# A selective scan in a 12-layer fp32 kernel: its input products moved from GpSimd to TensorE, and its chain of small operations reordered

## The edit

The inputs `u` are made by TensorE, straight into PSUM, where the scan reads them: `dt*x` is transposed (64 steps on the partitions), B is laid out on diagonals (`apart[t, n, t'] = B[t, n]` where `t = t'`), and their product is `u[channel, n, t']`, two products of 512 columns for a chunk. C is set on diagonals too and spread by a matrix of ones, in two products; the 32 products against identity columns go. VectorE sets B apart, GpSimd sets C apart; GpSimd also makes `x*D`, and no `u` any more. The projection that gave all 48 columns is split in two (16 rows for dt; B and C with the steps on partitions), and the chain to dt runs ahead of the second half of the z projection. ScalarE takes the absolute value that VectorE made, and calls Exp once on a scratch column behind Ln. The pieces are spread anew: TensorE does 2 of them ahead of the transposes, then 1, 4 and 15; VectorE's part of the keys gets a list of its own (`KEYS`), and it and GpSimd go less far by the end of the layer. A scratch tile of the experts shares another's memory, and the transposes of the rows use other PSUM banks.

```diff
-    BESIDE = (4, 6, 7, 9, 11, 16, 21, 26, 30)
+    BESIDE = (4, 6, 7, 11, 26, 30)
+    KEYS = (5, 6, 8, 11, 14, 17, 20, 23)
...
+    def u_banks(self, c):
+
+        return slice(4, 6) if c % 2 == 0 else slice(0, 2)
+
     def tensor(self, pe):
-        nc, env, ps, IC = self.nc, self.env, self.env.ps, self.IC
+        nc, env, ps, IC, N = self.nc, self.env, self.env.ps, self.IC, self.STATES
+        pieces = env.latent_keys.tensor_pieces
         env.norm.tensor(pe, self.n)
         env.stream.ready(pe, self.unit)
         w_in = env.stream.unit(self.unit, 0, (KD, 2 * self.INNER))
         w_x = env.stream.unit(self.unit + 1, 0, (IC, self.R))
         w_out = env.stream.unit(self.unit + 1, IC * self.R, (IC, D))
         w_dt = env.stream.unit(self.unit + 1, IC * (self.R + D), (self.INNER,))
-        for part in range(2):
-            for o in range(IC):
+
+        def up(part, blocks):
+            for o in blocks:
                 last = project(nc, ps[:, 1 + part, o * S:(o + 1) * S],
                                lambda k: w_in[:, k, (IC * part + o) * P:(IC * part + o + 1) * P], KD,
                                lambda k: env.hT[:, k, :])
-            last.then_inc(self.up_done, 1)
-        env.latent_keys.tensor_pieces(pe, self.BESIDE[1])
+            if blocks.stop == IC:
+                last.then_inc(self.up_done, 1)
+
+        up(0, range(IC))
         env.stream.ready(pe, self.unit + 1)
         pe.wait_ge(self.x_ready, 1)
-        project(nc, ps[0:self.R, 3, 0:S], lambda k: w_x[:, k, :], IC, lambda k: self.xT[:, k, :])\
-            .then_inc(self.dbc_done, 1)
-        env.latent_keys.tensor_pieces(pe, self.BESIDE[2])
-        pe.wait_ge(self.dbc_ready, 1)
-
+        project(nc, ps[0:self.RANK, 3, 0:S], lambda k: w_x[:, k, 0:self.RANK], IC, lambda k: self.xT[:, k, :])\
+            .then_inc(self.low_done, 1)
+        project(nc, ps[0:S, 5, 0:2 * N], lambda k: self.xT[:, k, :], IC, lambda k: w_x[:, k, self.RANK:])\
+            .then_inc(self.bc_done, 1)
+        up(1, range(IC // 2))
+        pe.wait_ge(self.low_ready, 1)
+        for c in range(IC):
+            last = nc.tensor.matmul(ps[:, 4, c * S:(c + 1) * S], w_dt[0:self.RANK, c * P:(c + 1) * P], self.low[:],
+                                    start=True, stop=True)
+        last.then_inc(self.dt_done, 1)
+        up(1, range(IC // 2, IC))
+        pieces(pe, self.BESIDE[1])
+
+        pe.wait_ge(self.bc_ready, 1)
+        pe.wait_ge(self.dtx_ready, 1)
+        for c in range(IC):
+            last = nc.tensor.transpose(ps[0:S, 5, c * P:(c + 1) * P], self.dtx[:, c, :], env.ident[:])
+        last.then_inc(self.dtx_turned, 1)
+        pe.wait_ge(self.B_apart, 1)
+        pe.wait_ge(self.dtxT_ready, 1)
+
+        def u(c):
+            banks = self.u_banks(c)
+            for half in range(2):
+                last = nc.tensor.matmul(ps[:, banks.start + half, :], self.dtxT[:, c, :],
+                                        self.apart[:, 0, 8 * half:8 * half + 8].rearrange("p n t -> p (n t)"),
+                                        start=True, stop=True)
+            last.then_inc(self.u_done, 1)
+
+        u(0)
+        pe.wait_ge(self.C_apart, 1)
         pe.wait_ge(self.zb_ready, 1)
-        for c in range(IC):
-            last = nc.tensor.matmul(ps[:, 2, c * S:(c + 1) * S], w_dt[0:self.RANK, c * P:(c + 1) * P],
-                                    self.dbc[0:self.RANK, :], start=True, stop=True)
-        last.then_inc(self.dt_done, 1)
-        env.latent_keys.tensor_pieces(pe, self.BESIDE[3])
-
-        for m in range(4):
-            if m == 2:
-
-                pe.wait_ge(self.mag_ready, 1)
-            for n in range(8):
-                row = self.RANK + 8 * m + n
-                last = nc.tensor.matmul(ps[:, (4, 5, 2, 3)[m], n * S:(n + 1) * S],
-                                        env.ident[0:self.R, row:row + 1].broadcast_to([self.R, P]), self.dbc[:],
-                                        start=True, stop=True)
-            if m % 2 == 1:
-                last.then_inc(self.spread_done, 1)
-        env.latent_keys.tensor_pieces(pe, self.BESIDE[7])
+        for half in range(2):
+            last = nc.tensor.matmul(ps[:, 2 + half, :], env.ones[0:S, :],
+                                    self.apart[:, 1, 8 * half:8 * half + 8].rearrange("p n t -> p (n t)"), start=True, stop=True)
+        last.then_inc(self.C_done, 1)
+        u(1)
+        for c in range(2, IC):
+            pieces(pe, self.BESIDE[c])
+            pe.wait_ge(self.scanned, c - 1)
+            u(c)
+        pieces(pe, self.BESIDE[4])
         pe.wait_ge(self.y_ready, 1)
         project(nc, ps[0:S, 1, 0:D], lambda c: self.y[:, c, :], IC, lambda c: w_out[:, c, :]).then_inc(self.out_done, 1)
-        env.latent_keys.tensor_pieces(pe, self.BESIDE[8])
+        pieces(pe, self.BESIDE[5])
 
     def scalar(self, act, step):
         nc, env, ps, IC = self.nc, self.env, self.env.ps, self.IC
+        pieces = env.latent_keys.scalar_pieces
         act.wait_ge(env.params_in, 32)
         nc.scalar.activation(self.A[:], env.par("A_log", IC, self.STATES), ACT.Exp).then_inc(self.A_exp, 1)
-        env.latent_keys.scalar_pieces(act, self.BESIDE[0])
-        env.latent_keys.scalar_pieces(act, self.BESIDE[2])
-        act.wait_ge(self.mag_ready, 1)
+        pieces(act, self.BESIDE[0])
+        act.wait_ge(self.raw_ready, 1)
+        step(nc.scalar.activation(self.mag[:], self.raw[:], ACT.Abs))
         step(nc.scalar.activation(self.mag[:], self.mag[:], ACT.Exp, scale=-1.0))
         nc.scalar.activation(self.mag[:], self.mag[:], ACT.Ln, bias=env.one[:]).then_inc(self.ln_ready, 1)
-        env.latent_keys.scalar_pieces(act, self.BESIDE[3])
-        act.wait_ge(self.spread_done, 1)
-        nc.scalar.copy(self.B[:].rearrange("p n t -> p (n t)"), ps[:, 4:6, :].rearrange("p b n -> p (b n)"))\
-            .then_inc(self.B_ready, 1)
+        nc.scalar.activation(self.warm[:], env.one[:], ACT.Exp)
+        act.wait_ge(self.dtx_turned, 1)
+        nc.scalar.copy(self.dtxT[:].rearrange("p c n -> p (c n)"), ps[0:S, 5, :]).then_inc(self.dtxT_ready, 1)
 
         act.wait_ge(self.zeros_ready, 1)
         for c in range(IC):
             act.wait_ge(self.logs_ready, c + 1)
             part = self.dA[:, c % 2, :, 1:]
             nc.scalar.activation(part, part, ACT.Exp).then_inc(self.dA_ready, 1)
-
-            if c > 0:
-                env.latent_keys.scalar_pieces(act, self.BESIDE[3 + c])
+            if c == 1 or c == 2:
+                pieces(act, self.BESIDE[1 + c])
         act.wait_ge(self.zb_ready, 1)
         nc.scalar.activation(self.zb[:], self.zb[:], ACT.Silu).then_inc(self.z_ready, 1)
-        env.latent_keys.scalar_pieces(act, self.BESIDE[7])
-        env.latent_keys.scalar_pieces(act, self.BESIDE[8])
+        pieces(act, self.BESIDE[5])
 
     def gpsimd(self, pool, step):
         nc, env, IC = self.nc, self.env, self.IC
-        shape = [P, self.STATES, S]
+        pieces = env.latent_keys.gpsimd_pieces
         env.norm.root(pool)
         nc.gpsimd.memset(self.dA[:, :, :, 0:1].rearrange("p c n o -> p (c n) o"), 0.0).then_inc(self.zeros_ready, 1)
-        env.latent_keys.gpsimd_pieces(pool, 4)
-        env.latent_keys.gpsimd_pieces(pool, self.BESIDE[3])
-        pool.wait_ge(self.dtx_ready, 1)
-        pool.wait_ge(self.B_ready, 1)
-
-        pool.wait_ge(self.u_ready, 1)
-        for c in range(1, IC):
-
-            wait(pool, self.scanned, c - 1)
-            nc.gpsimd.tensor_tensor(self.u[:, c % 2], self.dtx[:, c, :].unsqueeze(1).broadcast_to(shape), self.B[:], ALU.mult)\
-                .then_inc(self.u_ready, 1)
-
-            if c > 1:
-                env.latent_keys.gpsimd_pieces(pool, self.BESIDE[2 + c])
-        env.latent_keys.gpsimd_pieces(pool, self.BESIDE[7])
+        pieces(pool, self.BESIDE[0])
+        pool.wait_ge(self.bc_ready, 1)
+        self.set_apart(nc.gpsimd, 1).then_inc(self.C_apart, 1)
+        pool.wait_ge(self.delta_ready, 1)
+        nc.gpsimd.tensor_tensor(self.y[:], self.xT[:], env.par("D", IC).unsqueeze(2).broadcast_to([P, IC, S]), ALU.mult)\
+            .then_inc(self.skip_ready, 1)
+        pieces(pool, self.KEYS[6])
+
+    def set_apart(self, engine, which):
+
+        shape = [S, self.STATES, S]
+        return engine.tensor_tensor(self.apart[:, which], self.env.ident[0:S, 0:S].unsqueeze(1).broadcast_to(shape),
+                                    self.bc[:, which, :].unsqueeze(2).broadcast_to(shape), ALU.mult)
 
     def logs(self, c):
...
         dve.wait_ge(self.up_done, 1)
         nc.vector.tensor_tensor(self.xT[:], chunks(ps[:, 1, 0:IC * S]), wide(b_in[:, 0:IC]), ALU.add)\
             .then_inc(self.x_ready, 1)
+        dve.wait_ge(self.low_done, 1)
+        nc.vector.tensor_scalar(self.low[:], ps[0:self.RANK, 3, 0:S], env.par("b_x", 1)[0:self.RANK], None, ALU.add)\
+            .then_inc(self.low_ready, 1)
+        dve.wait_ge(self.bc_done, 1)
```

(67 more changed lines are left out.)

## The program it belongs to

```python
u_inner = u @ W_in.T + b_in                    # u: (64, 256) -> (64, 1024)
x, z = jnp.split(u_inner, 2, axis=-1)          # 512 each
dbc = x @ W_x.T + b_x                          # 48 columns: 16 low, 16 B, 16 C
delta_raw, B_ssm, C_ssm = dbc[..., :16], dbc[..., 16:32], dbc[..., 32:]
delta = jax.nn.softplus(delta_raw @ W_dt.T + b_dt)
A = -jnp.exp(A_log)                            # (512, 16)
def step(h, xs):
    dt_t, x_t, Bt, Ct = xs
    h = h * jnp.exp(dt_t[..., None] * A) + x_t[..., None] * (dt_t[..., None] * Bt[:, None, :])
    return (h, jnp.einsum('bdn,bn->bd', h, Ct))
y = scan(step)                                 # over 64 steps
y = (y + x * D) * (z * jax.nn.sigmoid(z))
out = y @ W_out.T + b_out                      # then a residual; a mixture of 8 experts follows
```

## The kernel as it stood

| | before |
|---|---|
| time, median of 3 runs | 474.96 us (474.15 to 476.07) |
| the profiled execution's own time | 471.08 us |
| its span, slowest core | 469.3 us |
| TensorE busy | 404.8 us (86%) |
| VectorE, ScalarE, GpSimd busy | 209.2, 164.6, 90.8 us |
| 50 to 80 us of the span: TensorE busy in 30.0 | 27.8 us, VectorE 14.5, GpSimd 12.7 |
| 80 to 110 us: TensorE busy in 30.0 | 23.1 us, VectorE 28.9, GpSimd 23.5 |
| TensorE's granted clock, 75 to 80 us, 80 to 85 us, 85 to 90 us | 0.50, 0.58, 1.00 |

### Its profile

The page is one execution under the profiler, slowest core; times in us unless marked ns, Lnnn a source line. Parts: engine busy times, 40 slices in busy tenths (PEclk is TensorE's granted clock), DMA queues, the critical chain, the costliest instruction groups (busy, mean ns, idle before and its releaser), DMA issues. The chain is left out here.

```text
span 469.3 us, 7057 instructions; the slowest of 8 cores (465.2 to 469.3 us)
## 1 busy us (share of the span) xinstructions
PE 404.8 (86%) x2914; PEld 263.2 (56%) x2914; DVE 209.2 (45%) x413; ACT 164.6 (35%) x279; POOL 90.8 (19%) x74
## 2 busy tenths in 40 slices
PE   2966699959999888989969879979887998998996
PEld 1655699848646565847735533436634674364353
DVE  0269438995612035455424675232214543365610
ACT  0347235554722234565321521130123541233211
POOL 0015336789330208400000000000000001210000
PEclk9979776998999999999996999999799998999999
DMA  7995220101999994600029999962200002690730
GB/s 216 318 316 191 91 89 1 45 1 51 229 374 334 344 341 133 223 0 2 3 98 292 364 318 324 305 209 91 89 0 1 1 1 91 202 304 34 237 99 6
DMA packets 12192, 74.77 MB, mean 159 GB/s; under 512 B 1408, under 2 KB 1792, under 8 KB 4608
## 3 DMA queue, kind: packets, MB, share of 16 engines
q1 hardware_dynamic: 12016, 74.19, 49.3%
q10 hardware_dynamic: 144, 0.13, 0.3%
HBM read 74.25 MB, written 0.07 MB: 158 GB/s over the span
## 5 line engine op out<-in xcount | busy, mean ns | idle before, releaser
L193 POOL TENSOR_TENSOR ln_rstd<-ln_mv,half_less 64x1 f32<-64x1 f32 x15 | 8.2, 545 | 247.4 <-DVE ln_mv L186 247.4
L140 PE MATMUL psum<-lk_weights_high,lk_xnT_part 128*128 128x256 f32 x128 | 40.5, 317 | 2.8 <-ACT lat_v L1006 2.4
L1025 POOL TENSOR_TENSOR lk_roots<-lk_sizes,half_less 128x8 f32<-128x8 f32 x16 | 30.3, 1892 | 46.4 <-DVE lk_sizes L1041 46.4
L141 PE MATMUL psum<-lk_weights_part,lk_xnT_part 128*128 128x256 f32 x128 | 38.3, 299 | 0.0
L142 PE MATMUL psum<-lk_weights_high,ctxT_part 128*128 128x256 f32 x128 | 38.1, 298 | 0.0
L151 PE MATMUL psum<-weight_ring,hT 128*64 128x512 f32 (+1 forms) x148 | 33.5, 579 | 0.4 <-DVE hT L210 0.4
L140 PEld LDWEIGHTS psum<-lk_weights_high,lk_xnT_part 128*128 128x128 f32 x128 | 26.5, 207 | 6.4 <-ACT lat_v L1006 3.9
L141 PEld LDWEIGHTS psum<-lk_weights_part,lk_xnT_part 128*128 128x128 f32 x128 | 26.7, 208 | 0.0
L142 PEld LDWEIGHTS psum<-lk_weights_high,ctxT_part 128*128 128x128 f32 x128 | 26.5, 207 | 0.0
L159 PE MATMUL psum<-consts 128*128 128x512 f32 x46 | 24.7, 662 | 2.0 <-PEq L2715 2.0
L993 ACT COPY lk_xn<-psum 128x512 f32<-128x512 f32 x16 | 9.3, 584 | 34.4 <-PE psum L142 34.4
(11 more groups left out here) (447 smaller groups left out, 834.6 us busy)
## 6 DMA issues: line engine op xcount, KB each, us to landing
weight_ring<-in_stream SPq DMA_DIRECT2D x41, 1024.0 KB, 12.8
more_weights<-in_stream SPq DMA_DIRECT2D x11, 1024.0 KB, 10.1
params<-in_params SPq DMA_DIRECT2D x2, 1202.0 KB, 20.4
weight_ring<-in_stream SPq DMA_DIRECT2D x4, 512.0 KB, 11.3
lk_weights<-in_latent_weights SPq DMA_DIRECT2D x4, 512.0 KB, 13.6
moe_b<-in_b SPq DMA_DIRECT2D x2, 768.0 KB, 11.1
more_weights<-in_stream SPq DMA_DIRECT2D x2, 768.0 KB, 8.7
ctxT<-in_ctxT SPq DMA_DIRECT2D x2, 512.0 KB, 8.1
```

What stands on the lines that cost most here:

```text
L140: nc.tensor.matmul(out, sh, mh, start=(k == 0), stop=False)
L141: nc.tensor.matmul(out, sh, ml, start=False, stop=False)
L1025: nc.gpsimd.tensor_tensor(roots, sizes, env.half_less[:].broadcast_to(shape), ALU.pow).then_inc(self.rooted, 1)
```

## Measured

The kernel now needs 1.5% less time.

| | before | after |
|---|---|---|
| time, median | 475.51 us (474.15 to 476.87, 4 runs) | 466.69 us (465.42 to 467.66, 4 runs) |
| ratio to before, 95% interval | | 0.985 (0.980 to 0.989) |
| the profiled execution's own time | 471.08 us | 467.66 us |
| its span: slowest core, mean of 8 | 469.3, 467.5 us | 465.8, 462.1 us |
| TensorE busy | 404.8 us | 399.5 us |

The medians differ by 8.8 us (5.1 to 9.4 by the interval). The two profiled executions differ by 5.4 us in the mean of their cores and by 3.5 us in the slowest; the profiled execution of before took 471.08 us, 3.1 less than the fastest of its timed runs. The traces explain 5.4 us; what is left of the medians' difference no trace here shows.

The account below looks back on a forecast made before the run. The scan layer was taken as bound by TensorE up to the first scan, then VectorE. Output projection 5.5 us sooner plus 2.4 us at the next norm gave 8 us, counted as 7 for the clock: 468.0 us, range 463.0 to 473.0.

Parts of the forecast that it names:

- The dt chain ahead of z and two pieces before the transposes bring the first scan 8 us sooner: Front of the scan layer: dt x x ready at about 63 us instead of 73.8, first scan near 70, 8 us earlier.
- TensorE's sum stays about even: TensorE's total work: 20 new records at 0.5 us each, and the transposes, replace 10.55 us of spreads.
- The first scan drops from 4.43 to about 2.3 us: First scan on VectorE: 4.43 us beside GpSimd's product should become the last scan's 2.29, a gain of 2 us.
- The 15 pieces ahead of the output projection bind the later rounds to TensorE, and 4 to 5 us are given back: Later scan rounds: VectorE's reductions wait for 15 TensorE pieces, costing 4 to 5 us; output projection starts 5.5 us sooner.
- The next norm no longer waits 3.14 us for GpSimd: 2.4 us: Next layer's norm: GpSimd stands less far behind, so the wait falls from 3.14 to about 0.7 us, gaining 2.4 us.
- The clock may dip in the denser stretch: TensorE's clock in the denser stretch: a possible dip, for which the sum of 8 us was counted as 7.

## Review

### Why the time fell, and where the prediction was right and wrong

**The main cause.** The first scan starts 6.8 us sooner behind h, the normalized input of the layer (22.4 us against 29.2, means of 8 cores), and the later rounds do not give it back. The scan layer is 5.4 us shorter (64.0 against 69.4 us), the spans 5.4 us (462.1 against 467.5), the median time 8.8 us with an interval that begins at 5.1. The start comes sooner because the chain to dt x x no longer stands behind half of the z projection and three pieces, and because the transposes and two products of 512 columns on TensorE replace the spreads of B, its copy and a VectorE product between dt x x and the scan. Neither part alone shortened the layer by more than half a microsecond in the mean. Means of 8 cores in us, the first column from the copy of h's transposes (h itself took 0.4 to 2.6 us by chance):

| kernel | to the first scan | first scan to the end of the last | scan layer |
|---|---|---|---|
| before | 26.2 | 27.2 | 69.4 |
| new order and pieces, old products | 23.7 | 31.9 | 73.4 |
| new products, old order | 26.8 | 29.6 | 74.1 |
| the same, TensorE's gaps filled | 25.1 | 26.2 | 68.9 |
| the changed kernel | 19.6 | 26.8 | 64.0 |
| the same, GpSimd's products put back unused | 19.6 | 31.8 | 69.3 |

- The new order of the queues without the move of u to TensorE made the layer 3 to 4 us longer than before. On the core read closely dt x x was ready 16.3 us behind h, but the spreads of B, its copy and VectorE's product then held the first scan until 26.8; and the part of the scans became 3 to 5.5 us longer, by two more reductions of keys and by small VectorE operations that took up to 1.6 instead of 0.17 us beside GpSimd.
- The new products in the old order took 74.1 us for the layer. With TensorE's gaps filled it was 68.9 us (67.8 to 68.1 on the three cores whose clock did not fall there), and the time was that of before (1.003, 0.996 to 1.010).
- With three unused GpSimd products put back into the changed kernel the layer took 69.3 us. That this is nearly what before took is chance: there the same products doubled the first scan (4.43 us) and left the small operations of the keys at 0.17 us, here they left the scans at 2.29 us and stretched the small operations to as much as 2.33.

**Direction, time and range.** The time fell, as forecast, by 1.5% (interval 1.1 to 2.0%), and 466.69 us lies in the range of 463 to 473 around 468.0. Part of that is luck. The 7 us forecast were 5.5 by the layer's output, 2.4 by the next norm and about 1 less for the clock; the traces show 5.4, nothing and no dip. That the median time fell by 8.8 us, 3.4 more than the traces, came from nothing in the sum.

**"The dt chain ahead of z and two pieces before the transposes bring the first scan 8 us sooner": right in kind, 1.2 us too much.** The order is the larger part: with it undone the first scan came 29.7 us behind h, 27.4 with TensorE's gaps filled. Two steps inside it missed and partly cancelled. The chain to dt x x was put at 63 us of the span, 13.9 us behind h; it took 17.2 (mean; 18.0 on core 1). From there to the first scan 7 us were put, and it took 5.2. TensorE did the chain's small products at a granted clock of 0.50, from 55 to 70 us of core 1; how much of the 3.3 us that is, no run separates. The next rows show it for the changed kernel, core 1 (stretch, length, busy us and count of TensorE, its weight loads, VectorE, ScalarE, GpSimd, then granted clock and DMA):

```profile
60.00:65.00 5.00, 5.00 (x30) 4.62 (x30) 0.45 (x2) 0.00 (x0) 1.89 (x1) 0.50 0.00 0
65.00:70.00 5.00, 5.00 (x24) 4.88 (x24) 2.71 (x6) 3.67 (x5) 0.35 (x1) 0.50 0.24 62
75.00:80.00 5.00, 5.00 (x21) 2.72 (x20) 4.92 (x5) 1.73 (x5) 0.57 (x1) 1.00 0.00 0
```

**"TensorE's sum stays about even": right by the rows.** u and C take five times 1.9 us and the transposes 0.6, in place of 10.55 us of spreads.

**"The first scan drops from 4.43 to about 2.3 us": right, 2.29.** No GpSimd operation ran beside it any more. Whether u in PSUM would have been enough, with a GpSimd product beside the scan, no run shows: with products put back, only the last 0.53 us of it had one beside it. For a smaller pair of operations the traces do show what the move changed. GpSimd's power operation on 128x8 began inside the second scan both before (core 0, the first two rows) and after (core 1); with u in SBUF it took 3.55 us and ended behind the scan, with u in PSUM 1.64, as without a scan:

```profile
87.95 2.29 DVE L595 TENSOR_TENSOR_SCAN ssm_state<-ssm_dA,ssm_u 128x1024 f32<-128x1024 f32 x1
88.12 3.55 POOL L1025 TENSOR_TENSOR lk_roots<-lk_sizes,half_less 128x8 f32<-128x8 f32 x1 [1.88 <-DVE lk_sizes L1041]
...
83.30 2.29 DVE L618 TENSOR_TENSOR_SCAN ssm_state<-ssm_dA,psum 128x1024 f32<-128x1024 f32 x1
83.47 1.64 POOL L1051 TENSOR_TENSOR lk_roots<-lk_sizes,half_less 128x8 f32<-128x8 f32 x1 [1.27 <-DVE lk_sizes L1067]
```

The Trainium skill, page "SBUF — State Buffer", section "Who interferes with whom", says that a VectorE instruction with two SBUF inputs contends with a GpSimd instruction that reads SBUF, and one with a single SBUF input outside the two-port modes does not. These traces agree: with both of the scan's inputs in SBUF the scan took 4.43 us beside a GpSimd product, and GpSimd's power operation 3.55 us beside a scan; with one input in PSUM the power operation took 1.64 us beside the scan, and the scan 2.29.

**"The 15 pieces ahead of the output projection bind the later rounds to TensorE, and 4 to 5 us are given back": the mechanism was wrong, and the size of the net came right by luck.** The layer's end was forecast 5.5 us sooner and came 5.4 us sooner. But the lead was 8.9 us instead of 10 (6.8 by the start, 2.1 by the first scan), and 3.5 us were given back instead of 4 to 5. And TensorE did not bind the rounds. VectorE was busy 4.6 to 4.9 of every 5 us from 75 to 105 us and waited for pieces 0.26 and 0.34 us only. What it gives back are its own operations. From the first scan to the end of the last lie 6 reductions of keys, each with its small operation, instead of 4 (0.86 us each), and an operation on the decays took 1.67 us instead of 1.21: together about the 2.1 us that the first scan had gained. One more reduction stands ahead of the last round's product, and the output projection starts about half a microsecond later behind y, as TensorE is still in a piece. From the last scan's end to the add of the output it is 1.75 us more.

**"The next norm no longer waits 3.14 us for GpSimd: 2.4 us": the wait fell as forecast, and was worth nothing.** h came 2.7 us sooner behind the add of the output and its transposed copy 2.7 us later behind h. TensorE has four pieces between the output projection and those transposes, from 110.8 to 116.2 us in the changed kernel, and only then turns to h. Before, GpSimd's delay lay in the shadow of the same pieces. Two runs show it. With GpSimd's backlog put back, h came 1.6 us later and everything from its transposed copy on at the same distance (66.9 us from the last scan's end to the experts' end, as without). With three of the pieces moved away the copy came 2.9 us sooner, and the experts ended 2.0 us later. So the step that failed is to count a wait on an engine's row as time of the kernel, without asking what the engine behind it was doing meanwhile.

**"The clock may dip in the denser stretch": it did not, on any core.** From 75 to 115 us all eight cores of the changed kernel were at 1.00. In before all eight had fallen, to between 0.50 and 0.70 in the window from 80 to 85 us, and core 0, below, to 0.50 from 75 us. So the clock moved the other way, up instead of down. TensorE's row had no gap there on any core; on core 0 it held, from 70.18 to 80.73 us, the 64 records of 64 columns that spread B and C:

```profile
70.00:75.00 5.00, 5.00 (x42) 4.86 (x40) 2.79 (x6) 3.51 (x6) 3.15 (x4) 0.89 0.02 3
75.00:80.00 5.00, 5.00 (x25) 5.00 (x25) 4.97 (x4) 3.38 (x4) 3.75 (x2) 0.50 0.00 0
```

The kernel with the new order and the old products fell in the same way, to 0.50 on all eight cores within its spreads (11.6 us on the core read closely). Gaps came before a fall too: in the kernel with the old order and the new products TensorE waited 1.5 and 1.9 us around the transposes, the clock fell to 0.50, and u(0) took 3.75 us on all 8 cores. With unused products in the gaps it took 1.95 on six cores and 2.4 on two whose clock was 0.81, and on three of the six the clock fell one product later. The Trainium skill, page "TensorE: Matmul & The Clock Gate", section "What's actually happening", says that the throttled state is the default and activity releases it. The run with the gaps filled agrees with it on the cores where the clock stayed up. What part of the 5.4 us the clock gives in the scans was not measured.

**What stays open.** The medians differ by 3.4 us more than the traced executions do, and no experiment here measured a time fine enough to say whether that is more than scatter. With the new order and the old products the first scan came 2.5 us sooner than before, and the scans then lost it with the new list of VectorE's pieces. The same with the old list was not run; it might keep a part of the gain by the order alone. Nor was it tried to keep GpSimd's work off h, which took 2.62 us on five of the eight cores of the changed kernel, nor to bring the clock up at the start of the layer, where TensorE stands idle for 3.6 us ahead of the transposes of h and then runs at 0.50 until 70 us.

### What to carry to other kernels

A wait that a row shows is worth its time only if the engine that uses the result would have been free: look at the queue of that engine up to the same moment, and count to the point where both meet. Where a chain leads to an engine that then runs without gaps, look for everything between the last input and its start, and change the order and the work together; either half can gain nothing alone. To know which one it was, keep the list of background work the same in both. A large GpSimd operation can cost VectorE more in its small operations on SBUF than in the large one beside it: they can stand as long as the GpSimd one runs. And a row of TensorE without gaps does not say that its clock is up; read the granted clock of the same stretch.

### What the runs showed of the hardware

- A VectorE tensor_scalar on 128x8 floats, 0.17 us alone, took 1.6 to 2.3 us beside GpSimd operations of 128x1024; a tensor_reduce of 128x512 beside one of them took 0.67 us, as elsewhere.
- The tensor_scalar on 64x256 that writes h took 2.62 or 1.4 us beside GpSimd operations of 128x512 and 0.40 us ahead of them.
- GpSimd's power operation on 128x8 took 3.55 us when it began inside a scan with both inputs in SBUF, and 1.64 us inside a scan with one input in PSUM, on all 8 cores.
- TensorE's granted clock fell to 0.50 behind two gaps of 1.5 and 1.9 us with 0.6 us of work between them, on all 8 cores, and also, with no gap in its row, within 10.6 us of products of 64 columns. At 0.50 its 512-column products took 3.6 to 3.75 us for four records instead of 1.9.
